# Soft mixture of 64 experts: passes over pairs of experts, a ring of seven pair slots, four column tiles

**Profiler page.** How to read it: one execution, slowest core, us unless ns; L and a number is a source line. 1 busy time by engine, 2 the same in 40 slices (tenths; PEclk the granted TensorE clock), 3 DMA queues, 4 the chain that set the end, 5 groups by cost and what they waited for, 6 DMA issues and landing times. The chain is left out here.

```text
span 1783.1 us, 19166 instructions
## 1 busy us (share of the span) xinstructions
PE 952.8 (53%) x5772; PEld 663.3 (37%) x5772; DVE 1033.4 (58%) x2454; ACT 684.2 (38%) x1196; POOL 51.8 (3%) x64
## 2 busy tenths in 40 slices
PE   2477968877687836841111124444334444313978
PEld 2245546544333425630000023333333333213766
DVE  5354333200000025659989989999699999773211
ACT  1112222100000002334060089999699999101222
POOL 6400000000000000000000000000000000000000
PEclk9989955688888867875555555555555555555989
DMA  9200000299989510000000000000000000001520
GB/s 217 73 1 1 0 1 1 64 252 264 262 236 253 156 18 0 0 1 1 0 0 0 0 1 1 1 1 1 3 1 1 1 1 1 1 0 30 150 72 24
DMA packets 81471, 93.09 MB, mean 52 GB/s; under 512 B 5603, under 2 KB 67101, under 8 KB 81390
## 3 DMA queue, kind: packets, MB, share of 16 engines
q1 hardware_dynamic: 79726, 90.96, 19.8%
q0 software_dynamic: 1664, 1.18, 0.4%
HBM read 89.69 MB, written 2.44 MB: 52 GB/s over the span
## 5 line engine op out<-in xcount | busy, mean ns | idle before, releaser
L1507 PE MATMUL psum<-qk_int 32*111 32x333 bf16 x576 | 76.2, 518 | 468.6 <-DVE smin L1419 162.4
L1507 PEld LDWEIGHTS psum<-qk_int 32*111 32x111 bf16 x576 | 27.0, 164 | 506.3 <-issue 276.5
L1609 DVE SCALAR_TENSOR_TENSOR e<-e,qa,pw 111x333 f32<-111x333 f32 x288 | 145.3, 559 | 3.6 <-ACT e L1697 3.6
L1689 ACT ACTIVATE w<-psum,shc,qa 111x333 uint16<-111x333 f32 x252 | 137.1, 617 | 15.2 <-PE psum L1507 15.2
L1708 ACT ACTIVATE sm<-e,lsum 111x333 uint16<-111x333 f32 x288 | 141.3, 563 | 2.3
L1418 DVE TENSOR_REDUCE smax<-psum 111x1332 f32 x72 | 110.3, 1532 | 12.3 <-PE psum L1507 12.3
L1031 DVE COPY gT<-psum 128x384 f32<-128x384 f32 x32 | 16.3, 552 | 169.1 <-PE psum L1060 169.0
L1419 DVE TENSOR_REDUCE smin<-psum 111x1332 f32 x72 | 110.2, 1531 | 0.0
L1697 ACT ACTIVATE e<-r,qa 111x1332 f32<-111x1332 uint16 x72 | 101.2, 1406 | 11.8 <-DVE r L1598 11.8
L1070 PE MATMUL psum<-w2b,gT 128*32 128x192 f32 x768 | 98.0, 328 | 13.1 <-DVE gT L1031 13.1
L1742 PE MATMUL psum<-ident,sf 111*111 111x111 f16 x864 | 97.4, 302 | 9.2 <-DVE sf L1627 9.2
(11 more groups left out here) (324 smaller groups left out, 1859.2 us busy)
## 6 DMA issues: line engine op xcount, KB each, us to landing
w1b<-in_w SPq DMA_DIRECT2D x64, 576.0 KB
w2b<-in_w SPq DMA_DIRECT2D x64, 576.0 KB, 8.4
r_w<-in_W SPq DMA_DIRECT2D x16, 576.0 KB
out<-r_out SPq DMA_DIRECT2D x8, 249.8 KB
w1b<-in_b SPq DMA_DIRECT2D x64, 3.0 KB
g<-in_x,idx POOLq DMA_INDIRECT x50, 4.9
r_b<-in_B SPq DMA_DIRECT2D x8, 83.2 KB
h<-in_txt SPq DMA_DIRECT2D x4, 115.5 KB
```

What stands on the lines that cost most here:

```text
L1507: mm = pe.matmul(P[0:TP, bank + r, 0:T], qi[32 * r:32 * r + 32, u, g, TP * t:TP * t + TP], qi[32 * r:32 * r + 32, u, HG + g, 0:T], start=T ...
L1609: ins = dve.scalar_tensor_tensor(out=e[:, g % 2, hh, :], in0=e[:, g % 2, hh, :], scalar=qa[0:TP, 16:17], in1=pw[:, hh, :], op0=ALU.add, op ...
L1689: ins = act.activation(w[:, g % 2, hh, :], P[0:TP, hh, 0:T], ACT.Identity, bias=shc[:, 4 * g + hh:4 * g + hh + 1], scale=qa[0:TP, 4:5])
```

**Timings so far.**

| what | value |
|---|---|
| time, median of 3 runs (range) | 1803.94 us (1792.37 to 1806.47) |
| span of the profiled execution | 1783.1 us |
| PE / DVE / ACT busy over the span | 53% / 58% / 38% |
| share of DMA engines, 400 to 440 us (expert passes) | 0.99 |
| first matmul of the experts starts | 339.42 us |
| store of the results issued / results back, bias added from | 632.03 us / 645.92 us |
| last statistics after `combine` | 680.80 us |
| dispatch, `xs` of one image (L960), 12 records | 2.14 us |

**Task.**

```python
xn = _l2norm(x, axis=2)
phin = scale * _l2norm(phi, axis=0)
logits = einsum('bmd,dnp->bmnp', xn, phin)
d = softmax(logits, axis=1)                  # dispatch: over tokens
c = softmax(logits, axis=-1)                 # combine: over the 64 experts
xs = einsum('bmd,bmnp->bnpd', xn, d)         # one row per image and expert
h = gelu(einsum('bnpd,ndh->bnph', xs, w1) + b1[None, :, None, :])
ys = einsum('bnph,nhd->bnpd', h, w2) + b2[None, :, None, :]
y = einsum('bnpd,bmnp->bmd', ys, c)
```

**Modification.** Experts are loaded as 32 pairs: w1 of a pair lies on 128 partitions, 64 per expert, with three input channels and so 9,216 contiguous bytes on each; w2 gives each partition 4,608 contiguous bytes per expert. A ring has seven slots of pairs. Four are loaded in the token stage, and three behind it, in space that the token stage gave back. A pass takes four pairs. For the first layer, TensorE goes over the column tiles innermost, so that neighbouring matmuls fall into four different ones; each matmul contracts 64 rows, three per expert and half of the hidden width instead of two of 96. The biases come in by one matmul with a selection matrix. The second layer also has the column tiles innermost. SyncE begins w1, ScalarE begins w2. The passes are unrolled without barriers, results are stored straight into `ys` in SBUF, and `combine` is one block that takes the statistics as it goes. The dispatch writes `xs` in the new layout by 18 matmuls per image instead of 6.

```diff
-WBUF = 8
+RING = 7
+HELD = 4
+PAIRS = NE // 2
+PASSES = PAIRS // 4
+K3 = C // 64
...
-        w1b = se("w1b", [H2 + 1, WBUF, 2, HID])
-        w2b = se("w2b", [128, WBUF, HJ, C])
-        def load_first(sp, e, n):
-            src = a["w1"][bass.ds(n, 1), :, :].rearrange("e (k p) f -> p (e k) f", k=2)
-            sp.dma_start(w1b[0:H2, e, :, :], src).then_inc(wload[e], 16)
-            sp.dma_start(w1b[H2:H2 + 1, e, 0, :], a["b1"][bass.ds(n, 1), :]).then_inc(wload[e], 16)
-        def load_second(sp, e, n):
-            src = a["w2"][bass.ds(n, 1), :, :].rearrange("e (j p) c -> p (e j) c", j=HJ)
-            sp.dma_start(w2b[:, e, :, :], src).then_inc(wload2[e], 16)
+        w1a = se("w1a", [128, HELD, K3 * HID])
+        w2a = se("w2a", [128, HELD, 2, HJ * C])
+        late = {}
+        def first_weights(n):
+            return w1a[:, n % RING, :] if n % RING < HELD else late["w1"][:, n % RING - HELD, :]
+        def second_weights(n):
+            return w2a[:, n % RING, :, :] if n % RING < HELD else late["w2"][:, n % RING - HELD, :, :]
+        def load_first(sp, n):
+            src = a["w1"][2 * n:2 * n + 2, :, :].rearrange("e (p k) f -> (e p) (k f)", k=K3)
+            sp.dma_start(first_weights(n), src).then_inc(wload[n % RING], 16)
+        def load_second(sp, n):
+            src = a["w2"][2 * n:2 * n + 2, :, :].rearrange("e (p j) c -> p e (j c)", j=HJ)
+            sp.dma_start(second_weights(n), src).then_inc(wload2[n % RING], 16)
...
+        late["w1"] = se("w1c", [128, RING - HELD, K3 * HID])
+        late["w2"] = se("w2c", [128, RING - HELD, 2, HJ * C])
+        with nc.Block() as block:
+            @block.sync
+            def _(sp):
+                for n in range(HELD, RING):
+                    load_first(sp, n)
+                    load_second(sp, n)
...
-                for e in range(WBUF):
-                    m["load_first"](sp, e, e)
-                for e in range(WBUF):
-                    m["load_second"](sp, e, e)
+                for n in range(HELD):
+                    m["load_first"](sp, n)
+                for n in range(HELD):
+                    m["load_second"](sp, n)
...
-                        for k in range(2):
+                        for k in range(K3):
                             for t in range(NT):
-                                mm = pe.matmul(P[0:H2, 6, k * NE:(k + 1) * NE], xn[:, u % 3, t, H2 * k:H2 * k + H2],
-                                               d[:, t, :], start=(t == 0), stop=(t == NT - 1))
+                                for odd in range(2):
+                                    mm = pe.matmul(P[64 * odd:64 * odd + 64, 6, k * PAIRS:(k + 1) * PAIRS],
+                                                   xn[:, u % 3, t, k:C:K3], d[:, t, odd:NE:2],
+                                                   start=(t == 0), stop=(t == NT - 1))
...
+        def store(queue, n, odd, r, done):
+            e = slot(n, odd, r)
+            queue.dma_start(ys[e:e + 1, :, :], yq[32 * r:32 * r + B, n % 2, odd, :]).then_inc(done, 16)
+                for n in range(PASSES - 1):
+                    fresh = range(RING + 4 * n, min(RING + 4 * n + 4, PAIRS))
+                    sp.wait_ge(s["h"], 2 * n + 2)
+                    for pair in fresh:
+                        m["load_first"](sp, pair)
+                for odd in range(2):
+                    sp.wait_ge(s["yb"], 2 * PASSES - 1 + odd)
+                    for r in range(0, 2):
+                        store(sp, PASSES - 1, odd, r, s["last"])
+                sp.wait_ge(s["last"], 64)
+            @block.gpsimd
+            def _(pool):
+                for n in range(PASSES):
+                    for odd in range(2):
+                        pool.wait_ge(s["yb"], 2 * n + odd + 1)
+                        for r in range(2 if n == PASSES - 1 else 0, 4):
+                            store(pool, n, odd, r, s[f"st{n % 2}"])
+                pool.wait_ge(s["st0"], 128 * (PASSES // 2))
+                pool.wait_ge(s["st1"], 128 * (PASSES // 2) - 64)
+            @block.scalar
+            def _(act):
+                for n in range(PASSES):
+                    if n >= 1:
+                        act.wait_ge(s["y"], 2 * n)
+                        for pair in range(RING + 4 * n - 4, min(RING + 4 * n, PAIRS)):
+                            m["load_second"](act, pair)
+                    for odd in range(2):
+                        at = 2 * n + odd
+                        if n >= 1:
+                            act.wait_ge(s["tr"], 2 * at - 2)
+                        for c in range(2):
+                            act.wait_ge(s["h"], at + 1)
+                            act.activation(g[:, odd, :].rearrange("p (j n) -> p j n", j=HJ)[:, :, 64 * c:64 * c + 64],
+                                           P[:, 2 * odd + c, 0:HH].rearrange("p (n j) -> p j n", j=HJ),
+                                           ACT.Gelu).then_inc(s["g"], 1)
+            @block.vector
+            def _(dve):
+                def select(n):
+                    if n >= 2:
+                        dve.wait_ge(s["y"], 2 * n - 2)
+                    for odd in range(2):
+                        first = slot(n, odd, 0)
+                        dve.tensor_copy(sel[:, n % 2, odd, :, :],
+                                        ident[0:NE, first:first + 7:2].unsqueeze(2).to_broadcast([NE, 4, 32])
+                                        ).then_inc(s["sel"], 1)
+                select(0)
+                for n in range(PASSES):
+                    if n + 1 < PASSES:
+                        select(n + 1)
+                    for odd in range(2):
+                        at = 2 * n + odd
+                        if n >= 1:
+                            dve.wait_ge(s["y"], at - 1)
+                        for c in range(2):
+                            dve.wait_ge(s["tr"], 2 * at + c + 1)
+                            dve.tensor_copy(gT[:, odd, 3 * c:3 * c + 3, :].rearrange("p j n -> p (j n)"),
+                                            P[:, 4 + c, 0:HH]).then_inc(s["gt"], 1)
+                        dve.wait_ge(s["y"], at + 1)
+                        if n >= 2:
+                            dve.wait_ge(s[f"st{n % 2}"], 128 * (n // 2))
+                        dve.tensor_copy(yq[:, n % 2, odd, :], P[:, 6 + odd, 0:C]).then_inc(s["yb"], 1)
+            @block.tensor
+            def _(pe):
+                def chosen(n, odd):
+                    return sel[:, n % 2, odd, :, :].rearrange("p r c -> p (r c)")
+                def first(n, odd):
+                    at = 2 * n + odd
+                    if n >= 1:
+                        pe.wait_ge(s["g"], 2 * at - 2)
+                    for c in range(2):
+                        o = P[:, 2 * odd + c, 0:HH]
+                        pe.wait_ge(s["sel"], at + 1)
+                        pe.matmul(o, chosen(n, odd), b1a[:, HH * c:HH * c + HH], start=True, stop=False)
+                        rows = slice(64 * odd, 64 * odd + 64)
+                        for k in range(K3):
+                            for r in range(4):
+                                pair = 4 * n + r
+                                if odd == 0 and c == 0 and k == 0:
+                                    pe.wait_ge(wload[pair % RING], 16 * (pair // RING) + 16)
+                                w = first_weights(pair)
+                                mm = pe.matmul(P[32 * r:32 * r + B, 2 * odd + c, 0:HH], xsT[rows, k, pair, :],
+                                               w[rows, HID * k + HH * c:HID * k + HH * c + HH],
+                                               start=False, stop=(k == K3 - 1))
+                    mm.then_inc(s["h"], 1)
+                def turn(n, odd):
+                    at = 2 * n + odd
+                    if at >= 1:
+                        pe.wait_ge(s["gt"], 2 * at)
+                    for c in range(2):
+                        if c == 0:
+                            pe.wait_ge(s["g"], 2 * at + 2)
+                        for j in range(3):
+                            mm = pe.transpose(P[:, 4 + c, 128 * j:128 * j + 128],
+                                              g[:, odd, 128 * (3 * c + j):128 * (3 * c + j) + 128], ident[:, :])
+                        mm.then_inc(s["tr"], 1)
+                def second(n, odd):
+                    at = 2 * n + odd
+                    if n >= 1:
+                        pe.wait_ge(s["yb"], at - 1)
+                    pe.matmul(P[:, 6 + odd, 0:C], chosen(n, odd), b2a[:, :], start=True, stop=False)
+                    pe.wait_ge(s["gt"], 2 * at + 2)
+                    for j in range(HJ):
+                        for r in range(4):
+                            pair = 4 * n + r
+                            if odd == 0 and j == 0:
+                                pe.wait_ge(wload2[pair % RING], 16 * (pair // RING) + 16)
+                            w = second_weights(pair)
```

(138 more changed lines are left out.)

**After the run.** The kernel now needs 7.2% less time.

The changed kernel takes 1667.42 us (median of 4 runs, 1660.9 to 1676.39), where the kernel before took 1804.39 us beside it; the ratio is 0.928, with a 95% interval of 0.923 to 0.933. The profiled execution went from 1783.1 to 1660.6 us.

A forecast was written before the change was run, and what follows sets the result against it. The prediction took the expert passes to be bound by loading weights; savings of 84 + 27 + 10 us less 12 for the dispatch, about 109 us, gave 1695 us, with a range of 1650 to 1745.

The forecast's parts named there:

- The loads bound the stage, and fewer bytes at a better rate shorten it.: Expert passes: 59 MB instead of 66 loads inside the stage at 335 GB/s, taking about 176 us instead of 260.
- the sum: Whole program: 84 us from loads, 27 and 10 from the end, minus 12 for the dispatch, about 109 us less.
- w1's lower rate comes from its 96 partitions.: Expert loads: w1 on 96 partitions moves 257 GB/s, w2 on 128 moves 327; with both on 128, 335 taken.
- TensorE keeps up because neighbouring tiles overlap.: Expert passes: neighbouring tiles overlap, as the scores' row tiles do, so a pass fits the 22 us the loads allow.
- the case without overlap: Expert passes: without overlap a pass needs some 33 us; with the lower clock too, about 56, the program about 1,890.
- The dispatch costs 12 us more.: Dispatch: L960 triples its matmuls, about 1.5 us more for each of 8 images, 12 us.
- The end shrinks by 27 us, the last pass by 10.: Behind the loads: without the HBM trip and two combine rounds, 51 us become about 24; last pass 25 to about 15.

**Why the prediction was right in size, with terms that were off.**

The main cause of the gain is that the experts' weights now come at 412 GB/s instead of 255, with TensorE just quick enough to use them. The loading stretch fell from 260 to 146 us, with the DMA engines busy for 98 to 100% of it before and after. The smaller part of these 114 us is due to fewer bytes: 59 instead of 66 MB at 255 GB/s would be 28 us, an estimate. For the rest it takes two things:

- **Faster loads.** Two things hold the rate up, and each was put back alone. With w2 again in runs of 768 bytes, w2 moves at 323 to 327 GB/s as before, the stretch from the first to the last expert matmul takes 211.4 us instead of 184.4, and the kernel 1710.7 us instead of 1667.4; part of that is ScalarE, held up in the issues while TensorE waits for its gelu, 32 us in all. With w1 on 96 partitions, and even a quarter of those weights left out, w1 alone moves at 243 GB/s instead of 424, that stretch takes 226.8 us, and the kernel 1706.1 us. With runs of 3,072 bytes for w1 on 128 partitions, w1 alone moves at 377 GB/s, so for w1 the partitions matter most and the runs for about a tenth.
- **Overlapping column tiles.** With the same loads, ring and queues but one column tile after the other, a pass takes TensorE 34.9 us, the DMA share falls to 0.63, the stretch from the first to the last expert matmul takes 299.1 us, which is more than the 291.0 of the kernel before, and the program 1788.3 us. Interleaved, and with nothing to load, a pass takes 19.2 us. The 59 MB take about 143 us at 412 GB/s, some 23 us for a pass of 9.4 MB, so TensorE fits with little to spare: without any loads that stretch is still 165.2 us long, against 184.4 with them.

Step by step, what the forecast of 1695 us had said:

- *The loads bound the stage, and fewer bytes at a better rate shorten it.* Right. The size was off: it took 335 GB/s, a little over the 327 that the trace of before showed for w2, and so 176 us for 59 MB. The measured 146 us are 30 less, the largest error of the sum. The trace before couldn't show what longer runs bring, as its longest run inside the stage, 3,072 bytes, was on 96 partitions.
- *w1's lower rate comes from its 96 partitions.* Right in the main: on 128 partitions with the old runs w1 alone moved 377 GB/s, on 96 partitions with the new runs 243, where the kernel before had 257 and the changed one has 424.
- *TensorE keeps up because neighbouring tiles overlap.* Right as a condition. The price it named for the case without overlap, 33 us for a pass at full clock, was measured as 34.9.
- *The dispatch costs 12 us more.* Wrong. One image's `xs` takes 2.13 us in 36 records, as it took 2.14 in 12. The forecast counted matmuls and left out that each now has half the moving columns and that two column tiles alternate; which of the two makes up for the number no run shows.
- *The end shrinks by 27 us, the last pass by 10.* Close: 51 us became 28, which is 23, and the stretch behind the last load went from about 25 to 17, which is 8.
- *Not in the sum:* the first load waits for a whole first layer of eight experts, 22 us at the lower clock, where before it began about 5 us into the stage, as the slots were given back one by one. And the way up to the experts grew by 9.7 us in the profiled executions. Some 7 us of that is the token stage: from 74 to 98 us TensorE ran at a granted clock of 0.59 after and 1.00 before. Five executions with the same instructions up to there start the stage at 349.1 to 361.5 us, the one of the kernel before at 339.4; how much of this is the change and how much the execution stays open.

The errors leaned both ways, so part of the sum's closeness is luck: the loads gained 30 us more than forecast and the dispatch cost 12 us less, against 17 us more of start-up, 9.7 us more ahead of the stage and 6 us less at the end. The gain came out at 137 us in the timed runs and 122.5 in the profiled ones, with 109 forecast.

What stays open is ScalarE's queue. With w2 begun by SyncE instead, the rate was the same 413 GB/s and the time 1679.2 us, with a range that overlaps that of the changed kernel. In that trace, as in the one with w1 in runs of 3,072 bytes, TensorE twice waits 3.4 to 6.4 us for w1, then runs at the lower clock, the pass takes 35.5 to 38.8 us with its wait instead of 19.2, and the DMA engines are idle for part of it (a share of 0.82 in such a stretch) since the ring is full. Such passes make up nearly all of what these two variants lost in the stage. Why the changed kernel got by with passes of 26.2 and 30.1 us, during which its DMA engines stayed busy, is open too.

**What to carry to other kernels.**

When a stage streams weights for thin matmuls, look at both limits: spread each load over all 128 partitions with long contiguous runs, and order the matmuls so that neighbours fall into different column tiles. Here next to nothing of the gain was left without the second, and some 30% of it was lost in the timed runs when one of the two weights was loaded much the old way; both at once was not run. Read a load's rate by the stretch in which it is alone under way; two layouts in one kernel then price each other. Ask also which engine begins the loads and what else it has to do, as with ScalarE and its gelu. Beside a ring of buffers, ask what happens after a short wait: here a wait of 3.4 us was followed by a pass at half clock, 16 us longer with the wait than one at full clock.

**What the runs showed of the hardware.**

- Four column tiles gave less than four times the speed. Twelve matmuls of the first layer, 24 records of 384 columns, take 2.12 us at full clock, where 12 matmuls at 0.33 us in a row are 3.96: 1.9 times. A quad's second layer, 48 records, takes 2.16 us instead of 6.13: 2.8 times. The Trainium skill, "TensorE: Matmul & The Clock Gate", section "Measured speedup vs the span model", gives 2.38 times for three column tiles; these two cases lie on either side of that.
- Runs of 768 bytes cost a fifth of the rate (327 against 412 GB/s), though the DMA engines counted as busy in both. The Trainium skill, "DMA: Bandwidth & Descriptors", section "Specifications", puts the least transfer for line rate at 512 bytes and one core's part of the HBM bandwidth at about 358 GB/s. The runs here differ on the first: 768 bytes were not enough. The second is the bandwidth of a stack divided by its two cores; here, with one core in use, 412 GB/s were held for over 100 us.
- Much the same wait can be cheap or dear. In the changed kernel, behind a wait of 4.5 us, the pass took 26.2 us instead of 19.2, at a mean granted clock of 0.87. With w2 begun by SyncE, behind a wait of 3.4 us, the pass took 35.5 us, at 0.62.
